# A GNN and attention kernel: ranking 240 non-loop edge columns instead of all 588, with one key one-hot made on ScalarE

## The chip, the cores and the metric

One core of a Trainium2 chip runs the whole program. The metric is device time in microseconds (us), the median of several runs. The engines are TensorE (PE, with its weight loads as PEld), VectorE (DVE), ScalarE (ACT), GpSimd (POOL) and SyncE (SP, which issues most DMAs). TensorE has two clock levels, 1.2 and 2.4 GHz; a granted clock of 1.00 in the profile is 2.4 GHz.

## The reference, cut to what matters

```python
src = concat([_s, _d, arange(50000)])     # 12,500 + 12,500 drawn edges, 50,000 self-loops
dst = concat([_d, _s, arange(50000)])     # then both sorted by dst: 75,000 edges
def gcn_norm(row, col):                   # row = src, col = dst
    deg  = segment_sum(ones, row)
    dinv = where(deg > 0, deg ** -0.5, 0)
    cdeg = segment_sum(dinv[row], col)
    cinv = where(cdeg > 0, cdeg ** -0.5, 0)
    return dinv[row] * cinv[col]
for W, b in three layers:
    val = gcn_norm(row, col)
    x = relu(segment_sum(val[:, None] * (x @ W)[col], row) + b)   # on layernorm(input), 50000 x 256
x = input + x
x = x + slice_attention(layernorm(x))     # 8 heads, 64 slices, then W_out
```

The edge list is the same for all layers, so the kernel sorts out once which edge adds which row to which node. One self-loop for each node, and some 195 other edges for each stretch of 588 edges, are what the edge list holds.

## The kernel before, in words

Nodes are cut into 391 tiles of 128. A node's tile is its number shifted right by 7, its lane the lowest 7 bits. The program is a row of phases with a barrier of all engines between them: weights, **edges**, **degrees**, the first projection with layer norm, then for each of three layers a general pass (skipped unless a flag is set) and a layer, then the slice attention and the writing back.

The **edge phase** is what the change rewrites. The 75,000 edges lie in SBUF as 128 partitions by `KE` = 588 columns, in the order of dst. After a setup on VectorE (integer shifts and masks give `src_tile`, `src_lane`, `other` = not a self-loop, and two numbers `key1` and `key2` that together encode dst and the rest of src), a loop takes one column of 128 edges at a time:

- VectorE makes `tile_hot` (128 x 391, a one-hot of the source tile, L552), GpSimd `lane_hot` (128 x 128, L440, from a copy of one column in `lane_col`, L438), ScalarE `other_hot` (`tile_hot` times `other`, L461) and `self_hot` (L464).
- TensorE adds `before_h` x `other_hot` into `ps_rank` (how many earlier edges have this source tile), and counts into `ps_deg` and `ps_self`.
- VectorE picks each edge's rank from `ps_rank` (L560, with an accumulator read behind it) and writes two one-hots of the rank, `rank_key1` and `rank_key2`, each times its key (L570, L572).
- TensorE completes `ps_rank` (`not_before_h`, then `ones_h` on the next column) and adds both keys into the slot tables `ps_key`. The last of these matmuls counts up `counted`, which frees the buffers.

`ps_rank` is two banks in turn, so the first matmul of column t+1 goes to the bank that column t-1 has finished. TensorE's order is `count(t)`, `finish(t-1)`, `count(t+1)`, `finish(t)` and so on. VectorE's is the rank of t, `tile_hot` of t+2, the keys of t. The one-hots have 4 buffers, the rank and key tiles 2. All loops are unrolled four times around a hardware loop.

After the loop VectorE copies the banks out, decodes the slots and sets `overflow_i` if a tile has more than 128 non-loop edges. With the flag set, the general pass of each layer (L1077) walks all 588 columns with indirect DMAs; without it the layers use the 391 x 128 slots. The **degree phase** behind it takes roots on ScalarE and VectorE and sums `dinv` in a second loop of 391 columns.

Of the kernel before, what the change touches and what calls it, by code (L numbers as in the profile page):

```python
# [22 lines left out]
PAD = 1 << 16  # L23
EPS = 1e-5
# [116 lines left out]
def gnn_ffn(nc, x, src, dst, gw, gb, W_fx, b_fx, W_x, b_x, W_slice, b_slice, W_q, W_k, W_v,  # L141
# [14 lines left out]
    EFULL, EREST = E // KE, E % KE  # L156
    LAYERS = len(gw)
# [16 lines left out]
    with ctx:  # L174
# [71 lines left out]
        src_f = sb("src_f", [P, KE])  # L246
        dst_f = sb("dst_f", [P, KE])
        other = sb("other", [P, KE])
# [133 lines left out]
        with Phase(nc) as c:  # L382
            slot_keys = [sb(f"slot_keys{i}", [P, NT], c=c) for i in range(2)]
            deg = sb("deg", [P, NT], c=c)
            src_tile = sb("src_tile", [P, KE], c=c)
            src_lane = sb("src_lane", [P, KE], c=c)
            own_edge = sb("own_edge", [P, KE], c=c)
            key1 = sb("key1", [P, KE], c=c)
            key2 = sb("key2", [P, KE], c=c)
            scratch_i = sb("scratch_i", [P, KE], I32, c)  # L390
            scratch_f = sb("scratch_f", [P, KE], c=c)
            tile_hot = sb("tile_hot", [P, 4, NT], FP16, c)
            lane_hot = sb("lane_hot", [P, 4, P], FP16, c)
            self_hot = sb("self_hot", [P, 4, P], FP16, c)
            other_hot = sb("other_hot", [P, 4, NT], FP16, c)
            lane_col = sb("lane_col", [P, 4], c=c)
            rank = sb("rank", [P, 2], c=c)
# [4 lines left out]
            most = sb("most", [P, 1], c=c)  # L402
            dec = [sb(f"dec{i}", [P, NT], I32, c) for i in range(3)]
# [5 lines left out]
            ps_self = ps("ps_self", [P, NT], c=c)  # L409
            ps_key = [ps(f"ps_key{i}", [P, NT], c=c) for i in range(2)]  # L410

            cleared = sem("edges_cleared", c)
            edges_in = sem("edges_in", c)
            split = sem("edges_split", c)
# [3 lines left out]
            self_hot_made = sem("self_hot_made", c)  # L418
            other_hot_made = sem("other_hot_made", c)
            ranked = sem("prefix_in_psum", c)  # L420
            rank_read = sem("rank_read", c)
            keys_made = sem("rank_keys_made", c)
# [4 lines left out]
            with nc.Block() as block:  # L427
                @block.gpsimd
                def _(pool):
# [3 lines left out]
                    for t in steps(pool, 0, KE, 4):  # L433
# [34 lines left out]
                def _(pe):  # L468
# [20 lines left out]
                    def finish(t):  # L489
# [4 lines left out]
                        if t.plus(1).exists():  # L494
                            q1 = t.plus(1).slot(4)
                            add(ps_rank[b], ones_h[:], other_hot[:, q1, :])
# [1451 lines left out]
```

## Time and profile before

| what | us |
|---|---|
| median of 3 runs (5434.17 to 5437.68) | 5434.55 |
| the profiled execution, its own time | 5435.84 |
| its span | 5434.1 |
| busy in the span: PE / DVE / ACT / POOL | 5116.3 / 4072.6 / 2994.7 / 2529.7 |

The profile shows one execution. The engines' busy shares are means over phases that have different limits, so a change to one phase is read from that phase's own stretch: the windows view gives each engine's busy time there, the view by lines the duration of one instruction, and the timeline the distance from one start to the next. A duration is longer than the distance between two starts where instructions overlap in an engine.

### The profile page before, as it was taken

Reading aid. Unit: us, or ns where it says so; the run is one execution under the profiler, and the core shown is the slowest. Engines: PE = TensorE matmul, PEld = TensorE weight load, DVE = VectorE, ACT = ScalarE, POOL = GpSimd, SP = SyncE. Lnnn points to the kernel's source line nnn. Section 1 sums busy time; section 2 is a strip of 40 time slices with the busy share of each in tenths; the row PEclk is TensorE's granted clock in tenths of the full one; section 3 lists DMA queues with packets and bytes.
Section 4 is the critical chain, followed back from the end, with each engine's and each line's share of the span. In section 5 each row is a group of like instructions: output and inputs, shape, how many; then the busy total and the mean of one; then the engine's idle time right before and its main releaser. Section 6 shows DMA issues by size and latency. Waiting matters only on the chain. (4 is left out here: it accounts for less than half of the span.)

```text
span 5434.1 us, 147440 instructions
## 1 busy us (share of the span) xinstructions
PE 5116.3 (94%) x29364; PEld 4028.2 (74%) x29364; DVE 4072.6 (75%) x12972; ACT 2994.7 (55%) x11153; POOL 2529.7 (47%) x4455
## 2 busy tenths in 40 slices
PE   5999986777998999989999899999999999799999
PEld 2444442225887888878888688888888888699999
DVE  5999996667774666656666688888888888577777
ACT  2777763334664333333333688888888888233333
POOL 2666657884223666656666444444444444000000
PEclk9999998998999999999999899999999999799999
DMA  0000002224775777767777455555555555388888
GB/s 25 0 0 0 0 0 63 60 60 154 242 242 176 209 207 206 207 179 207 206 208 204 148 175 176 174 174 175 173 175 175 174 174 172 128 284 283 283 283 266
DMA packets 788408, 875.74 MB, mean 161 GB/s; under 512 B 103448, under 2 KB 656177, under 8 KB 788356
## 3 DMA queue, kind: packets, MB, share of 16 engines
q1 hardware_dynamic: 680436, 746.75, 43.3%
q0 software_dynamic: 56304, 77.18, 6.4%
q10 hardware_dynamic: 51616, 51.26, 2.8%
q8 instruction: 16, 0.26, 0.0%
q14 instruction: 36, 0.29, 0.0%
HBM read 592.60 MB, written 358.90 MB: 175 GB/s over the span
## 5 line engine op out<-in xcount | busy, mean ns | idle before, releaser
L1261 POOL DMA_INDIRECT others<-features,row x782 | 789.5, 1010 | 403.8 <-issue 198.8
L1651 ACT ACTIVATE ex<-ps_log,nmx 128x64 f32<-128x64 f32 x3128 | 934.7, 325 | 49.1 <-DVE nmx L1594 1.3
L1346 ACT ACTIVATE hT<-ps_sum,gbT 128x128 f32<-128x128 f32 x1564 | 489.8, 364 | 787.9 <-PE ps_sum L1285 745.2
L1295 PE MATMUL ps_out<-gw_sb,hT 128*128 128x256 f32 x3128 | 805.6, 380 | 0.0
L1525 PE MATMUL ps_tok<-xn,w 128*128 128x257 f32 x3128 | 741.6, 380 | 0.6 <-DVE w L1607 0.6
L1651 ACT ACTIVATION_READ_ACCUMULATOR ex<-ps_log,nmx 128x1 f32 x3128 | 680.3, 217 | 0.0
L1329 DVE TENSOR_SCALAR y<-ps_out,cinv 128x256 f32<-128x256 f32 x782 | 378.0, 483 | 399.9 <-PE ps_out L1295 395.3
L1525 PEld LDWEIGHTS ps_tok<-xn,w 128*128 128x128 f32 x3128 | 593.6, 190 | 84.2 <-DVE w L1607 1.3
L1285 PE MATMUL ps_sum<-pick,others 128*128 128x128 f32 x3128 | 569.7, 277 | 9.6 <-DMA others<-features,row 9.6
L1295 PEld LDWEIGHTS ps_out<-gw_sb,hT 128*128 128x128 f32 x3128 | 535.8, 191 | 40.9 <-issue 0.4
L1474 POOL DMA_INDIRECT others<-features,row x391 | 434.5, 1111 | 177.5 <-POOL row L1191 87.2
L1884 ACT ACTIVATE o_wT_high<-o_psT 128x512 fp32r<-128x512 f32 x391 | 234.4, 599 | 511.9 <-PE o_psT L1861 511.9
L1285 PEld LDWEIGHTS ps_sum<-pick,others 128*128 128x128 f32 x3128 | 485.3, 195 | 32.5 <-DMA others<-features,row 10.8
L1072 PE MATMUL o_ps<-mix_high,o_wT_high 128*128 128x256 f32 x1564 | 472.0, 302 | 0.0
L1281 PE MATMUL ps_sum<-ident,scaled_own 128*128 128x128 f32 x1564 | 439.6, 281 | 27.3 <-DVE scaled_own L1321 27.0
L461 ACT ACTIVATE other_hot<-tile_hot,other 128x391 f16<-128x391 f16 x588 | 365.7, 622 | 176.9 <-DVE tile_hot L552 176.9
L1594 DVE TENSOR_REDUCE nmx<-ps_log 128x8 f32<-128x512 f32 x391 | 270.4, 691 | 234.1 <-PE ps_log L1074 234.1
L1073 PE MATMUL o_ps<-mix_low,o_wT_high 128*128 128x256 f32 x1564 | 437.2, 280 | 0.0
L1074 PE MATMUL o_ps<-mix_high,o_wT_low 128*128 128x256 f32 x1564 | 437.2, 280 | 0.0
L733 PE MATMUL ps_sum<-hot_tile,hot_lane 128*128 128x391 f32 x782 | 327.5, 527 | 101.4 <-DVE hot_tile L821 82.2
L1896 DVE TENSOR_TENSOR o_wT_low<-o_psT,o_wT_high 128x512 fp32r<-128x512 f32 x391 | 270.3, 691 | 201.4 <-ACT o_wT_high L1884 201.4
L440 POOL TENSOR_SCALAR lane_hot<-iota,lane_col 128x128 f16<-128x128 f32 x588 | 354.3, 603 | 119.1 <-POOL lane_col L438 119.1
(278 smaller groups left out, 12569.1 us busy)
## 6 DMA issues: line engine op xcount, KB each, us to landing
own<-features SPq DMA_DIRECT2D x1173, 128.0 KB
features<-y SPq DMA_DIRECT2D x782, 128.0 KB
slice_weights<-w SPq DMA_DIRECT2D x391, 256.0 KB, 2.1
o_w<-slice_weights SPq DMA_DIRECT2D x195, 512.0 KB
x_rows<-y SPq DMA_DIRECT2D x391, 128.0 KB, 3.1
xres<-in_x SPq DMA_DIRECT2D x390, 128.0 KB, 2.7
o_x<-x_rows SPq DMA_DIRECT2D x195, 256.0 KB
out<-o_o SPq DMA_DIRECT2D x195, 256.0 KB
```

The costliest lines, as they stand in the source:

```text
L1072: nc.tensor.matmul(out, high, right[0], start=start, stop=False)
L1073: nc.tensor.matmul(out, high, right[1], start=False, stop=False)
L1074: return nc.tensor.matmul(out, low, right[0], start=False, stop=stop)
L1261: nc.gpsimd.indirect_dma_start(out=others[b][:], out_offset=None, in_=source[0:NT * P, :], in_offset=bass.IndirectOffsetOnAxis(ap=row[:, r ...
L1281: nc.tensor.matmul(ps_sum[q][:, part], scaled_own[:, q, part], ident[:], is_transpose=True, start=True, stop=False)
L1285: last = nc.tensor.matmul(ps_sum[q][:, part], others[o][:, part], pick[:, q, :], start=False, stop=True)
L1295: last = nc.tensor.matmul(ps_out[b], hT[:, q, f * P:(f + 1) * P], k["w"][:, f, :], start=(f == 0), stop=(f == FC - 1))
L1329: V.tensor_scalar(y[:, q, :], ps_out[b], k["cinv"][:, bass.ds(t.n, 1)], None, ALU.mult).then_inc(y_done, 1)
L1346: last = nc.scalar.activation(hT[:, q, part], ps_sum[q][:, part], ACT.Relu, bias=k["bT"][:, f:f + 1])
L1474: nc.gpsimd.indirect_dma_start(out=others[b][:], out_offset=None, in_=source[0:NT * P, :], in_offset=bass.IndirectOffsetOnAxis(ap=row[:, r ...
L1525: last = nc.tensor.matmul(ps_tok[i], w[0:n, q, i * P:(i + 1) * P], xn[0:n, t.slot(X), :], start=first, stop=final, skip_group_check=True)
L1651: nc.scalar.activation(ex[:, b, part], ps_log[b][:, part], ACT.Exp, bias=nmx[:, b, h:h + 1], accum_out=tot[:, b, h:h + 1]).then_inc(exp_do ...
```

## The change

Self-loops no longer pass through the column loop. In the setup the first self-loop of each node is recognised with a running maximum (a scan in each partition, two small TensorE matmuls to carry it over partitions, and another scan). The other edges are packed into one 32-bit number each. 30 rounds of an instruction that finds the 8 largest of 588 and one that replaces them pull up to `KC` = 240 such numbers out of each partition, and `src_tile`, `src_lane`, `key1`, `key2` are decoded from these, now 240 wide. The loop then runs over 240 columns. `other_hot`, `self_hot` and `ps_self` are gone; the degrees get the self-loop added later. The one-hot `rank_key1` moves to ScalarE in two steps: the squared distance of each position to the rank (Square), then Relu of key1 minus key1 times that. Flags are set as well if the self-loops are not exactly 50,000 or if a partition holds more than 240 other edges; a degree pass for that case is added in the degree phase. In the inputs of the reference (seed 0) the fullest partition has 216 other edges and there are exactly 50,000 first self-loops.

The core of the diff:

```diff
+                    for r in range(KC // 8):
+                        top = best[:, 8 * r:8 * r + 8]
+                        ch.link(V.max(top, packed[:]))
+                        ch.link(V.match_replace(packed[:], top, packed[:], NOTHING))
...
                 @block.scalar
                 def _(act):
                     act.wait_ge(split, 1)
-                    for t in steps(act, 0, KE, 4):
-                        b = t.slot(4)
-                        if t.reused(4):
-                            act.wait_ge(counted, t.plus(-3).n)
-                        act.wait_ge(tile_hot_made, t.n + 1)
-                        nc.scalar.activation(other_hot[:, b, :], tile_hot[:, b, :], ACT.Copy,
-                                             scale=other[:, bass.ds(t.n, 1)]).then_inc(other_hot_made, 1)
-                        act.wait_ge(lane_hot_made, t.n + 1)
-                        nc.scalar.activation(self_hot[:, b, :], lane_hot[:, b, :], ACT.Copy,
-                                             scale=own_edge[:, bass.ds(t.n, 1)]).then_inc(self_hot_made, 1)
+                    for t in steps(act, 0, KC, 4):
+
+                        b = t.slot(2)
+                        act.wait_ge(rank_read, t.n + 1)
+                        nc.scalar.activation(apart[:, b, :], iota_h[:, :P], ACT.Square,
+                                             bias=minus_rank[:, b:b + 1]).then_inc(apart_made, 1)
+                        act.wait_ge(apart_made, t.n + 1)
+                        if t.reused(2):
+                            act.wait_ge(counted, t.plus(-1).n)
+                        nc.scalar.activation(rank_key1[:, b, :], apart[:, b, :], ACT.Relu,
+                                             bias=key1[:, bass.ds(t.n, 1)],
+                                             scale=minus_key1[:, bass.ds(t.n, 1)]).then_inc(key1_made, 1)
...
-                        pe.wait_ge(keys_made, (t.n + 1) * 2)
-                        add(ps_key[0], rank_key1[:, b, :], tile_hot[:, q, :])
-                        add(ps_key[1], rank_key2[:, b, :], tile_hot[:, q, :]).then_inc(counted, 1)
+                        pe.wait_ge(key2_made, t.n + 1)
+                        add(ps_key[1], rank_key2[:, b, :], tile_hot[:, q, :])
+                        pe.wait_ge(key1_made, t.n + 1)
+                        add(ps_key[0], rank_key1[:, b, :], tile_hot[:, q, :]).then_inc(counted, 1)
...
                 @block.scalar
                 def _(act):
+                    act.wait_ge(deg_ready, 1)
                     nc.scalar.activation(root[:], dinv[:], ACT.Sqrt).then_inc(rooted, 1)
```

TensorE in the hardware loop of the edge phase, before: `count` of one column (first three matmuls), then `finish` of the column before it. The suffix of a name is the number of the phase.

```order
L476 MATMUL ps_rank1_2<-other_hot_2,before_h 128x391
L476 MATMUL ps_deg_2<-tile_hot_2,lane_hot_2 128x391
L476 MATMUL ps_self_2<-tile_hot_2,self_hot_2 128x391
L492 REGISTER_ALU
L476 MATMUL ps_rank0_2<-other_hot_2,not_before_h 128x391
L476 MATMUL ps_rank0_2<-other_hot_2,ones_h 128x391
L497 REGISTER_ALU
L476 MATMUL ps_key0_2<-tile_hot_2,rank_key1_2 128x391
L476 MATMUL ps_key1_2<-tile_hot_2,rank_key2_2 128x391
```

The same place now:

```order
L512 MATMUL ps_rank1_2<-tile_hot_2,before_h 128x391
L512 MATMUL ps_deg_2<-tile_hot_2,lane_hot_2 128x391
L525 REGISTER_ALU
L512 MATMUL ps_rank0_2<-tile_hot_2,not_before_h 128x391
L512 MATMUL ps_rank0_2<-tile_hot_2,ones_h 128x391
L512 MATMUL ps_key1_2<-tile_hot_2,rank_key2_2 128x391
L512 MATMUL ps_key0_2<-tile_hot_2,rank_key1_2 128x391
```

Six matmuls stand in place of seven, and the one that needs `rank_key1` is now the last of its column.

ScalarE ahead of and in its loop, now (two columns; `minus_rank` is what VectorE has just picked):

```order
L488 ACTIVATE apart_2<-iota_h,minus_rank_2 128x128
L493 ACTIVATE rank_key1_2<-apart_2,key1_2,minus_key1_2 128x128
L73 UNCONDITIONAL_BRANCH
L73 ISA
L488 ACTIVATE apart_2<-iota_h,minus_rank_2 128x128
L492 REGISTER_ALU
L493 ISA
L493 ACTIVATE rank_key1_2<-apart_2,key1_2,minus_key1_2 128x128
```

ScalarE has moved from a place ahead of the rank to one behind it.

VectorE, one column in its loop, before:

```order
L560 ISA picked_2,rank_2<-ps_rank1_2,tile_hot_2 128x391
L560 ISA rank_2 128x1
L552 ISA
L552 TENSOR_SCALAR tile_hot_2<-iota_h,src_tile_2 128x391
L570 ISA
L570 TENSOR_SCALAR rank_key1_2<-iota_h,rank_2,key1_2 128x128
L572 REGISTER_ALU
L572 TENSOR_SCALAR rank_key2_2<-iota_h,rank_2,key2_2 128x128
```

and now:

```order
L649 ISA picked_2,minus_rank_2<-ps_rank1_2,tile_hot_2 128x391
L649 ISA minus_rank_2 128x1
L639 ISA
L639 TENSOR_SCALAR tile_hot_2<-iota_h,src_tile_2 128x391
L659 ISA
L659 TENSOR_SCALAR rank_key2_2<-minus_iota_h_2,minus_rank_2,key2_2 128x128
```

One TENSOR_SCALAR of each column has left VectorE.

## Rows read from the trace of the kernel before

**Rows 1.** Windows view: start:end and length in us, busy us (instructions), granted clock.
```profile
200.00:400.00 200.00, 200.00 (x1157) 93.27 (x1156) 198.30 (x827) 150.57 (x330) 132.11 (x331) 1.00 0.00 0
...
798.00:836.00 38.00, 5.56 (x18) 1.93 (x15) 26.81 (x69) 2.00 (x3) 3.14 (x8) 0.59 0.09 33
...
900.00:1200.00 300.00, 228.73 (x549) 87.50 (x550) 193.52 (x891) 110.05 (x274) 244.52 (x549) 1.00 0.23 60
```

**Rows 2.** View by lines, 0 to 1400 us: busy us, mean ns, idle before.
```profile
L560 DVE CUSTOM_DVE_ANT_0 picked<-ps_rank,tile_hot 128x391 f32<-128x391 f32 x588 | 327.7, 557 | 9.5 <-PE ps_rank L476 3.5
...
L464 ACT ACTIVATE self_hot<-lane_hot,own_edge 128x128 f16<-128x128 f16 x588 | 226.7, 386 | 0.0
```

**Rows 3.** The edge loop's timeline: start, duration, engine; one VectorE column, then the next.
```profile
401.52 0.56 DVE L560 CUSTOM_DVE_ANT_0 picked<-ps_rank,tile_hot 128x391 f32<-128x391 f32 x1
...
402.02 0.08 DVE L560 DVE_READ_ACCUMULATOR2_ANT rank<- 128x1 f32 x1
402.02 0.32 DVE L552 TENSOR_SCALAR tile_hot<-iota_h,src_tile 128x391 f16<-128x391 f16 x1
...
402.25 0.31 DVE L570 TENSOR_SCALAR rank_key<-iota_h,rank,key 128x128 f16<-128x128 f16 x1
...
402.46 0.62 ACT L461 ACTIVATE other_hot<-tile_hot,other 128x391 f16<-128x391 f16 x1 [0.38 <-DVE tile_hot L552]
...
402.70 0.56 DVE L560 CUSTOM_DVE_ANT_0 picked<-ps_rank,tile_hot 128x391 f32<-128x391 f32 x1
```

**Rows 4.** Timeline: hand-offs from TensorE to VectorE, and matmuls one behind another.
```profile
87.87 0.49 PE L476 MATMUL ps_rank<-other_hot,before_h 128*128 128x391 f16 x1
88.20 0.33 PE L476 MATMUL ps_deg<-tile_hot,lane_hot 128*128 128x391 f16 x1
...
88.37 0.33 PE L476 MATMUL ps_self<-tile_hot,self_hot 128*128 128x391 f16 x1
...
88.51 0.56 DVE L560 CUSTOM_DVE_ANT_0 picked<-ps_rank,tile_hot 128x391 f32<-128x391 f32 x1 [0.98 <-PE ps_rank L476]
```

**Rows 5.** The view of tile rank_key: first and last start of its instructions.
```profile
L570 DVE TENSOR_SCALAR rank_key<-iota_h,rank,key x588: 294/302/315, 85.8 to 798.2; 128x128 f16<-128x128 f16 x196
```

**Rows 6.** Timeline of the setup on VectorE, up to the first one-hot.
```profile
69.14 0.47 DVE L522 CAST dst_f<-dst_i 128x588 f32<-128x588 int32 x1
69.64 0.77 DVE L523 TENSOR_TENSOR other<-src_f,dst_f 128x588 f32<-128x588 f32 x1
...
81.93 0.55 DVE L552 TENSOR_SCALAR tile_hot<-iota_h,src_tile 128x391 f16<-128x391 f16 x2
```

**Rows 7.** Timeline, GpSimd at the loop's start, where nothing holds it, and ScalarE's table load.
```profile
82.33 1.28 ACT L461 ACT_TABLE_LOAD   x1 [82.33 <-DVE tile_hot L552]
...
83.10 0.18 POOL L438 COPY lane_col<-src_lane 128x1 f32<-128x1 f32 x1
...
83.48 0.60 POOL L440 TENSOR_SCALAR lane_hot<-iota,lane_col 128x128 f16<-128x128 f32 x1 [0.20 <-POOL lane_col L438]
...
84.03 0.19 POOL L438 COPY lane_col<-src_lane 128x1 f32<-128x1 f32 x1
```

**Rows 8.** View by lines, ScalarE: an activation with two pointer operands, in the last layer.
```profile
L1641 ACT ACTIVATE xn<-y,shift,rstd 128x256 f32<-128x256 f32 x391 | 249.7, 639 | 30.1 <-DVE shift L1581 30.1
```

**Rows 9.** Timeline behind the loop: bank copies, decoding, and the start of the degree phase.
```profile
800.35 0.57 DVE L583 COPY deg<-ps_deg 128x391 f32<-128x391 f32 x1 [1.60 <-PE ps_key L508]
...
805.00 0.36 DVE L593 TENSOR_SCALAR fb<-slot_keys 128x391 f32<-128x391 f32 x1
...
820.29 2.60 DVE L755 RECIPROCAL raised<-root 128x391 f32<-128x391 f32 x1 [1.39 <-ACT root L705]
...
826.25 0.29 DVE L766 COPY by_tile<-ps_t 128x128 f32<-128x128 f32 x1 [0.57 <-PE ps_t L726]
...
834.56 0.35 DVE L793 SCALAR_TENSOR_TENSOR picked_dinv<-iota,slot_node,near 128x128 f32<-128x128 f32 x1 [3.40 <-DMA near<-dinv_rows]
```

**Rows 10.** The page, costliest groups: GpSimd's indirect DMAs in the first two layers.
```profile
L1261 POOL DMA_INDIRECT others<-features,row x782 | 789.5, 1010 | 403.8 <-issue 198.8
```

More of the change, by code:

```diff
@@ L23 @@
 PAD = 1 << 16
+NOTHING = -3e38
 EPS = 1e-5
@@ L156, in gnn_ffn @@
     EFULL, EREST = E // KE, E % KE
+    KC = 240
+    assert N <= 50176 and KC % 8 == 0
     LAYERS = len(gw)
@@ L245, in gnn_ffn @@
         dst_i = sb("dst_i", [P, KE], I32)
-        src_f = sb("src_f", [P, KE])
-        dst_f = sb("dst_f", [P, KE])
-        other = sb("other", [P, KE])
+        clipped_src = sb("clipped_src", [P, KE])
+        edge = sb("edge", [P, KE])
+        deg = sb("deg", [P, NT])
         overflow_i = sb("overflow_i", [P, 1], I32)
@@ L510, in _ @@
                     last.then_inc(swept, 1)
+                    pe.wait_ge(tallied, 1)
+                    nc.tensor.matmul(ps_small[:, 0:2], ones[:], totals[:], start=True, stop=True).then_inc(totalled, 1)
                 @block.vector
@@ L540, in _ @@
-                    ch.count += 2
-                    ch.wait()
-                    ch.link(V.tensor_copy(src_i[:], src_f[:]))
-                    V.tensor_copy(dst_i[:], dst_f[:]).then_inc(split, 1)
+                    ch.mark(V.tensor_copy(src_f[:], src_i[:]))
+                    ch.mark(V.tensor_copy(dst_f[:], dst_i[:]))
+                    ch.link(V.memset(seen_before[:], 0.0))
+                    ch.mark(V.tensor_scalar(edge[:], src_f[:], float(PAD), None, ALU.is_lt))
+                    ch.link(V.tensor_tensor(own_edge[:], src_f[:], dst_f[:], ALU.is_equal))
@@ new lines, in _ @@
+                    ch.link(V.tensor_tensor(regular[:, 1:KE], node_seen[:, 1:KE], packed[:, 1:KE], ALU.is_gt))
+                    ch.mark(V.tensor_reduce(tally[:, 0:1], regular[:], AX.X, ALU.add))
+                    ch.link(V.tensor_tensor(other[:], edge[:], regular[:], ALU.subtract))
+                    ch.mark(V.tensor_reduce(tally[:, 1:2], other[:], AX.X, ALU.add))
+                    bits = packed[:].bitcast(I32)
+                    ch.link(V.tensor_scalar(scratch_i[:], dst_i[:], 256, None, ALU.add))
@@ L569, in slot_keys_of @@
                             dve.wait_ge(counted, t.plus(-1).n)
-                        V.tensor_scalar(rank_key1[:, b, :], iota_h[:, :P], rank[:, b:b + 1],
-                                        key1[:, bass.ds(t.n, 1)], ALU.is_equal, ALU.mult).then_inc(keys_made, 1)
-                        V.tensor_scalar(rank_key2[:, b, :], iota_h[:, :P], rank[:, b:b + 1],
-                                        key2[:, bass.ds(t.n, 1)], ALU.is_equal, ALU.mult).then_inc(keys_made, 1)
-                    for t in steps(dve, -2, KE, 4, end=KE, ahead=2):
+                        V.tensor_scalar(rank_key2[:, b, :], minus_iota_h[:], minus_rank[:, b:b + 1],
+                                        key2[:, bass.ds(t.n, 1)], ALU.is_equal, ALU.mult).then_inc(key2_made, 1)
+                    dve.wait_ge(split, 1)
+                    for t in steps(dve, -2, KC, 4, end=KC, ahead=2):
                         at(t, 0, ranks)
@@ L829, in _ @@
                         dve.wait_ge(cdone, 1)
-                    ends = ch.count + ch.base
                     V.tensor_scalar(mask[:], sums[:], 0.0, None, ALU.is_gt).then_inc(maskd, 1)
```

283 lines of the change are left out of this document (196 added, 87 removed).

## The prediction

> **What bounds the kernel now.** The change touches the edge phase and the start of the degree phase, so I read those stretches, not the page's busy shares. The edge loop's first one-hot starts at 81.93 us [rows 6] and the first bank is copied out at 800.35 us [rows 9]: 718.4 us, 13% of the span. In the windows view the reader sees 198.3 of 200 us busy on DVE, with the clock at 1.00 [rows 1]; PE also reads 200.0, but matmuls overlap, so for PE the distance between starts counts. That is 0.165 us (88.20 to 88.37 [rows 4], where the print rounds), seven to a column: 1.155 us. For DVE the timeline gives 0.50 (rank), 0.23 (`tile_hot`), and 0.45 for the two keys, 0.22 each: 1.18 us from rank to rank [rows 3]. The mean is (798.2 - 85.8) / 587 = 1.214 us a column [rows 5]; the rest is the turn of the loop, once in four columns. DVE waited only 9.5 us in 588 columns [rows 2]. So DVE bounds the loop, and PE is 0.06 behind it.
>
> **The loop after.** Columns fall from 588 to 240. What does one cost? Four bounds compete.
> - DVE loses one key: 1.214 - 0.22 = 1.00 us.
> - PE: six matmuls, 6 x 0.165 = 0.99 us.
> - POOL, where nothing holds it, starts a column at 83.10 and the next at 84.03: 0.93 us [rows 7].
> - A new chain. `rank_key1` is made behind the rank, PE waits for it with the last matmul of column t-1, and right behind stands the first matmul of column t+1, whose result DVE needs for its next rank but one. From the rank's start at t-1 to the rank's start at t+1: 0.57 until the accumulator read ends (402.02 + 0.08 - 401.52 = 0.58); DVE to ACT 0.12 (402.34 to 402.46) [rows 3]; Square of 128 elements 0.40 (0.386 for a copy of that shape with one pointer operand [rows 2]); the wait of ACT on itself, g, which no row shows: DVE needs 0.03 between linked instructions (69.14 + 0.47 to 69.64 [rows 6]), POOL 0.20 [rows 7], I take 0.08, nearer to DVE, the engine whose short instructions ACT's resemble most; Relu with two pointers 0.50; ACT to PE 0.07; one matmul spacing 0.165; and from a matmul's start to DVE 0.48 (a warm matmul's 0.33, plus 0.15 from 88.36 to 88.51 [rows 4]). Sum 2.385 us for two columns, 1.19 each. With g from 0.03 to 0.20 it is 1.17 to 1.25.
>
> Relu's 0.50 comes from a row with two pointers, 256 elements in 0.639 [rows 8]; less 128 elements at 0.9 ns it is 0.52, less 128 at 1.1 ns 0.50. The Trainium skill (ScalarE: Activation LUTs, What ACT_TABLE_LOAD costs) gives 186 ns plus 0.833 ns for an element, and 93 ns for each pointer: 0.386 for Square, as [rows 2] has it for one pointer, and 0.479 for Relu. By it a column would be 0.01 shorter.
>
> So the chain, not an engine, is latest: 1.19, plus 0.01 for loop turns that hit it, 1.20. What this hides: `lane_hot` has four buffers and needs 0.98 us (0.18, 0.20 and 0.60 [rows 7]) from the moment one is free, with more than two columns of time for it; without that cover it would be some 1.2 us a column too. The added wait of DVE's rank on `apart_made` of column t-2 has gone by long before; behind it stand `tile_hot` and `rank_key2`, so it would cost directly if not. With the first columns at the lower clock, ScalarE's table load of 1.28 us (on the path before too [rows 7]) and the end, I add 6 us: 240 x 1.20 + 6 = 294, against 718.4. **Gain 424 us.** Bounds: 1.00 a column gives 472, 1.25 gives 412.
>
> **Setup.** Before: 68.6 to 81.93, 13.3 us. Prices from start to start: one-input instructions at 588 wide 0.50, two-input ones 0.77 + 0.03 = 0.80 [rows 6]. At 391 wide a one-input one is 0.36 + 0.04 = 0.40 [rows 9], so it falls by 0.5 ns an element, a two-input one by twice that: at 240 wide 0.32 and 0.45.
> - Up to the scan: 3 x 0.50, 3 x 0.80 and small ones, 4.0. Scan over 588: 0.80 if it streams as an addition does, 3.9 at the rate of the reciprocal (2.60 for 391 [rows 9]); I take 1.3.
> - Two trips over PE at 0.57 idle each ([rows 9], the copy at 826.25), with their copies and the small scan: 2.0.
> - Telling regular from other: 0.56 + 4 x 0.80 + 0.2 = 4.0. Packing: 5 x 0.50 + 4 x 0.80 = 5.7.
> - Extraction: 30 rounds of a maximum and a replacement over 588. No row shows either. The nearest is the two-input instruction that passes 588 elements at one a cycle: 0.80. The replacement first takes in eight values, so 0.95. 30 x 1.75 = **52.5 us**. Lower end: both at 0.50, 30 us. Upper end: both at the reciprocal's rate, 30 x 7.8 = 234 us. I stay by the first row, since a compare is as simple as an addition.
> - Decoding and clipping: 19 x 0.32, 5 x 0.45, 5 x 0.50 and small ones, 11.5.
>
> Together 81.0, so 67.7 more than before. All of it is exposed: every instruction is linked to the one before it and PE, ACT and POOL wait for `split`. The Trainium skill (VectorE: DVE Perf Modes, First, the fixed hardware budget) has the eight maxima found by eight comparators in one pass; it would speak for the 0.80.
>
> **Behind the loop.** One bank copy (0.48) and five 391-wide instructions (5 x 0.40) go. Four 391-wide ones (2 x 0.40, 2 x 0.60), five of one or two elements (some 0.19 each) and a trip over PE (0.6) come: +1.0 us. In the degree phase two instructions (0.8), the flag read ahead and the later start of ScalarE's table load (1.28, before hidden behind DVE's end of phase) come on the path: +2.5 us. Four 588-wide instructions go there, but they lay beside the DMA that DVE then waits 3.40 us for [rows 9]: nothing gained. The slot loop, the projection and the layers keep their instructions, and SP and POOL their queues.
>
> **Sum.** -424 + 67.7 + 1.0 + 2.5 = -352.8. On the profiled execution's 5435.84 that is 5083; it lies 1.3 us above the median, so I predict 5082 us.
>
> **Rivals.**
> 1. The chain is shorter than it reads, since matmul ends are modelled, and DVE and PE are the bound at 1.00 a column. 48 us less: 5034. For it: 0.15 and 0.07 are hand-offs read from ends that a model gives. Against: two activations in a row are 0.9 us by themselves.
> 2. Extraction is dearer: two cycles an element, 1.40 and 1.55 instead of 0.80 and 0.95: 36 us more, 5118. For it: neither has a row, and the reciprocal shows that not all pass at one a cycle. Somewhat between also counts here.
> 3. PE's clock falls in the loop. It waits on a chain, 0.99 of 1.20 us in use. At 1.2 GHz a matmul is 0.33 apart, a column 1.98: 187 us more, 5269. Against: in the slot loop the clock stays at 1.00 with 76% of the time busy [rows 1]; it fell to 0.59 only where PE had next to nothing to do (798 to 836).
> 4. Slower: Square and Relu need different tables and ScalarE loads one ahead of each. A load is 1.28 us [rows 7]; ACT would need 0.40 + 0.50 + 2.56, 3.46 us a column: 240 x 3.46 + 6 = 836 instead of 294, so 5624. It turns to the slower side from 2.67 us a column ((718.4 - 6 - 71.2) / 240). Against: in the built order one load stands ahead of ScalarE's loop and none in it. The Trainium skill (ScalarE: Activation LUTs, Table sets: the hidden batching unit) says that a switch costs 2.7 us and that relu is in every set; by this too there is none.
> 5. The change does not do what it says: the flag comes up, by a wrong count. Then each layer walks 588 columns with three indirect DMAs each: 3 x 588 x 3 x 1.01 us = 5.3 ms more at least [rows 10]. Against: 216 of 240 at most, and a count of 50,000.
>
> The move of one key alone is worth little: with both keys on DVE a column would be DVE's 1.214, so it brings 240 x 0.014 = 3 us. The Trainium skill (ScalarE: Activation LUTs, Rules for kernel authors) puts relu, add and multiply on VectorE; the rows make it a draw here, since VectorE is what fills up and ScalarE is idle, but its chain takes the gain.
>
> **How the numbers follow.** Forecast 0.61, with its own range from 5060 to 5105 (0.05 us a column and a fifth of the extraction either way); rival 1 0.14; rival 2 0.19; rival 3 0.03; rival 4 0.01; rival 5 0.02. The range takes in rivals 1 and 2: 5030 to 5130. A measurement here tells 0.2%, 11 us, from no change. All but rivals 4 and 5 are faster by more: 0.97; same 0.01, for a sum of errors; slower 0.02.
>
> **What would show it.** Right: rank to rank on DVE at 1.17 to 1.25 us, DVE idle some 0.2 us a column with PE as the releaser, PE's key matmul waiting for ScalarE's `rank_key1`; MAX and its replacement at 0.8 to 0.95 us each; 60 instructions in about 52 us; the first bank copy near 443 us instead of 800. Wrong: a column near 1.00 with ACT never waited for (rival 1), MAX over 1.2 us (rival 2), a clock near 0.5 in the loop (rival 3).

## The result, and the profile after

The changed kernel takes 5073.66 us (median of 4 runs, 5071.54 to 5077.77), the kernel before 5436.11 us (median of 4, 5434.17 to 5439.51): a ratio of 0.9334, with a 95% interval from 0.9317 to 0.935. That is 362.5 us less. The profiled execution is 5073.97 us by itself, with a span of 5072.2 us, 361.9 less than the span before. By stages, each from its first instruction to the first of the next:

| stage | before, us | after, us | difference | the prediction's |
|---|---|---|---|---|
| start, to the setup | 68.64 | 69.57 | +0.93 | 0 |
| setup, to the first `tile_hot` | 13.29 | 77.41 | +64.1 | +67.7 |
| column loop, to the first bank copy | 718.42 | 302.97 | -415.5 | -424 |
| behind the loop, to the degree phase | 18.16 | 19.23 | +1.07 | +1.0 |
| degree phase, to the first `picked_dinv` | 16.05 | 17.60 | +1.55 | +2.5 |
| slot loop and projection | 888.2 | 888.0 | -0.2 | 0 |
| first two layers | 1288.3 | 1272.5 | -15.8 | 0 |
| last layer and slices | 1696.6 | 1692.1 | -4.5 | 0 |
| writing back | 726.4 | 732.8 | +6.4 | 0 |

The first five rows, the start and the stages that the change touches, give -347.8 us, and the last four, which it leaves alone, -14.1.

**The loop, by windows.** After: start:end and length in us, then busy us (instructions) of PE, PEld, DVE, ACT, POOL, the granted clock, DMA share, GB/s. It answers to the first of [rows 1].
```profile
150.00:250.00 100.00, 93.67 (x479) 43.93 (x477) 83.21 (x319) 72.56 (x161) 63.37 (x160) 1.00 0.00 0
```
Before, DVE was busy 198.3 of 200 us. Now it is busy 83 of 100, PE 94, ACT 73 and POOL 63, at full clock: no engine is full. That points to a chain, which the experiments test. (100 us now hold some 80 columns, 161 activations at two each.)

**Its rate.** After, the view of the tile `rank_key`, the instruction on ScalarE: duration in ns (least, median, most), then first and last start. It answers to [rows 5].
```profile
L493 ACT ACTIVATE rank_key<-apart,key,minus_key x240: 492/493/495, 151.7 to 448.2; 128x128 f16<-128x128 f32 x120
```
(448.2 - 151.7) / 239 = 1.2406 us a column, against 1.2134 before. A column has become slightly dearer, though each engine has less to do in one.

**The chain.** After, the timeline of two columns, and of the turn of the loop that follows: start, duration, engine, line. It answers to [rows 3].
```profile
300.76 0.56 DVE L649 CUSTOM_DVE_ANT_0 picked<-ps_rank,tile_hot 128x391 f32<-128x391 f32 x1 [0.28 <-PE ps_rank L512]
...
301.26 0.08 DVE L649 DVE_READ_ACCUMULATOR2_ANT minus_rank<- 128x1 f32 x1
...
301.37 0.40 ACT L488 ACTIVATE apart<-iota_h,minus_rank 128x128 f32<-128x128 f16 x1 [0.20 <-DVE minus_rank L649]
...
301.92 0.49 ACT L493 ACTIVATE rank_key<-apart,key,minus_key 128x128 f16<-128x128 f32 x1
...
302.47 0.10 PEld L512 LDWEIGHTS ps_key<-tile_hot,rank_key 128*128 128x128 f16 x1 [0.47 <-ACT rank_key L493]
...
302.65 0.33 PE L512 MATMUL ps_rank<-tile_hot,before_h 128*128 128x391 f16 x1
...
303.11 0.57 DVE L649 CUSTOM_DVE_ANT_0 picked<-ps_rank,tile_hot 128x391 f32<-128x391 f32 x1 [0.20 <-issue]
...
303.75 0.33 PE L512 MATMUL ps_rank<-tile_hot,before_h 128*128 128x391 f16 x1
...
304.41 0.57 DVE L649 CUSTOM_DVE_ANT_0 picked<-ps_rank,tile_hot 128x391 f32<-128x391 f32 x1 [0.26 <-ACT apart L488]
...
304.81 0.10 PEld L512 LDWEIGHTS ps_key<-tile_hot,rank_key 128*128 128x128 f16 x1 [0.47 <-ACT rank_key L493]
...
305.27 0.34 PE L512 MATMUL ps_rank<-tile_hot,before_h 128*128 128x391 f16 x1
...
305.65 0.49 ACT L493 ACTIVATE rank_key<-apart,key,minus_key 128x128 f16<-128x128 f32 x1 [0.23 <-ACT apart L488]
...
305.75 0.57 DVE L649 CUSTOM_DVE_ANT_0 picked<-ps_rank,tile_hot 128x391 f32<-128x391 f32 x1 [0.28 <-PE ps_rank L512]
```
The rank at 300.76 ends with its accumulator read at 301.34. Square follows at 301.37 and ends at 301.77, Relu stands from 301.92 to 302.41, and only at 302.47 can PE load `rank_key1` as weights. Behind that comes the next column's first matmul, at 302.65, and its result frees the rank at 303.11. The chain of the prediction is there link by link, 2.35 us for two columns. Where it binds is said by the waits.

**Who waits for whom.** After, the view of waits from 152 to 448 us: us in all, times, longest.
```profile
PEld ps_key L512 <- ACT rank_key L493: 93.5, 237, 1.5
...
ACT apart L488 <- DVE minus_rank L649: 40.2, 175, 0.5
...
DVE picked L649 <- PE ps_rank L512: 18.5, 62, 1.6
DVE picked L649 <- ACT apart L488: 14.6, 55, 0.3
...
DVE picked L649 <- issue: 11.9, 59, 0.3
```
In 237 of 240 columns PE's weight load waits for `rank_key1`, 0.39 us each time. (The matmuls lose less, about 1.24 - 6 x 0.165 = 0.25 us a column, since the loads run ahead of them.) DVE's own waits, 45 us, come in three sorts, each about 60 times, which is once for each turn of a loop unrolled four times. The pattern of rank starts is 300.76, 301.86, 303.11, 304.41, 305.75, and repeats. Even and odd columns form a chain each, and both lose the same at the turn. On the one, PE's next matmul starts 0.46 behind the load of `rank_key1` (304.81 to 305.27) instead of 0.18 (302.47 to 302.65). On the other, the rank starts 0.66 behind its matmul (303.75 to 304.41) instead of 0.46, and Relu stands 0.23 behind Square instead of 0.15. Each comes to 0.28 us in four columns. The one put down to `apart` is not a true wait for that tile: it comes once in four columns, and its Square (of two columns before) was over long before DVE started.

**The loop's edge.** After, the timeline of ScalarE where the loop starts, in code that is written out ahead of the hardware loop:
```profile
149.97 1.28 ACT L488 ACT_TABLE_LOAD   x1 [149.97 <-DVE minus_rank L649]
151.26 0.40 ACT L488 ACTIVATE apart<-iota_h,minus_rank 128x128 f32<-128x128 f16 x1
151.69 0.49 ACT L493 ACTIVATE rank_key<-apart,key,minus_key 128x128 f16<-128x128 f32 x1
```
One table load for both functions, as the built order had it. Between Square and Relu lie 0.03 us here, in each of the four columns that are written out, and 0.15 in the hardware loop above (301.77 to 301.92).

**The setup.** After, the timeline on DVE. It answers to [rows 6].
```profile
73.36 1.38 DVE L564 TENSOR_TENSOR_SCAN most_seen<-node_seen 128x588 f32<-128x588 f32 x1
...
75.42 0.28 DVE L567 COPY seen_row<-ps_small 1x128 f32<-1x128 f32 x1 [0.68 <-PE ps_small L500]
...
86.07 0.77 DVE L596 MAX8 best<-packed 128x8 f32<-128x588 f32 x1
...
86.88 0.09 DVE L597 MATCH_VALUE_LOAD packed<-best,packed 128x8 f32 x1
86.95 0.75 DVE L597 MATCH_REPLACE8 packed<-best,packed 128x588 f32<-128x588 f32 x1
87.74 0.77 DVE L596 MAX8 best<-packed 128x8 f32<-128x588 f32 x1
...
136.34 0.28 DVE L600 TENSOR_SCALAR real<-best 128x240 f32<-128x240 f32 x1
...
146.98 0.56 DVE L639 TENSOR_SCALAR tile_hot<-iota_h,src_tile 128x391 f16<-128x391 f16 x2
```
A round is 87.74 - 86.07 = 1.67 us, and 30 of them, 86.07 to 136.34, take 50.3 us. Both instructions pass 588 elements in the time of a two-input one (0.77 [rows 6]). The scan takes 1.38, between the two ends of the prediction. Everything else stands still meanwhile, as it must.

**Behind the loop.** After, the timeline of DVE and ScalarE. It answers to [rows 9].
```profile
449.95 0.56 DVE L671 COPY deg<-ps_deg 128x391 f32<-128x391 f32 x1 [1.88 <-PE ps_key L542]
...
452.48 0.16 DVE L678 TENSOR_SCALAR bad<-ps_small 128x1 f32<-128x1 f32 x1 [0.48 <-PE ps_small L546]
...
469.09 1.28 ACT L810 ACT_TABLE_LOAD   x1 [20.40 <-PEq L126]
...
471.81 0.53 ACT L810 ACTIVATE root<-dinv 128x391 f32<-128x391 f32 x1 [1.44 <-DVE dinv L883]
...
486.78 0.37 DVE L926 SCALAR_TENSOR_TENSOR picked_dinv<-iota,slot_node,near 128x128 f32<-128x128 f32 x1 [5.67 <-DMA near<-dinv_rows]
```
The loop's first bank copy is at 449.95 us instead of 800.35. The table load of the degree phase did not stand behind the new wait on `deg_ready`: it ran as soon as the phase began, and ScalarE then stood idle for 1.44 us until `dinv` was there. DVE's wait for the DMA grew from 3.40 to 5.67 us; its own 588-wide instructions ahead of it are gone, and as the prediction said, nothing was gained by that.

### The profile page after: what moved, and what is told of

Same layout as the page of the kernel before. It is cut to its first block and busy times, and to the rows that moved or that the text cites. A ratio compares the mean times of both kernels' runs of the same rounds, so it can differ in the third digit from the quotient of the medians.

```text
span 5072.2 us, 131276 instructions
## 1 busy us (share of the span) xinstructions
PE 4672.0 (92%) x26692; PEld 3837.2 (76%) x26692; DVE 3680.6 (73%) x11118; ACT 2666.9 (53%) x10457; POOL 2241.1 (44%) x3759
## 5 line engine op out<-in xcount | busy, mean ns | idle before, releaser
L1604 POOL TENSOR_TENSOR ve<-mv,eps 128x1 f32<-128x1 f32 x391 | 70.7, 181 | 684.3 <-DVE mv L1718 682.5
L1163 PE MATMUL ln_ps_out<-gw_sb,ln_xnT 128*128 128x256 f32 x1564 | 372.0, 381 | 0.0
```

## The experiments

"Again" below is the changed kernel itself, run in the same session as the three experiments that follow it. The kernel before gave 5436.1 us in the session of the result and from 5431.6 to 5433.8 in the three of the experiments. Totals of the experiments' sessions therefore differ by about 2 us, and the result's by up to 4.5; for the loop, the stretch from the first `tile_hot` to the first bank copy is compared, which repeats within 0.5 us for the same kernel.

**Again.** No edit.

> The changed kernel as it stands, to see what moves from one execution to the next. All theories: the column loop again 303 us (1.24 us a column), extraction 50.3 us. In the first profiled execution the stages that the change does not touch (from the second loop on) were 14 us shorter than before. If that is scatter of single executions, these stages will differ from the first profile by several us; if it belongs to the kernel, the two graph layers take 1272 us again within 3 us.

5066.6 us (5062.78 to 5069.9), ratio 0.933 (0.9315 to 0.9346). The loop took 302.9 us at 1.2406 a column, the same rate as in the result. The first two layers took 1264.2 us, 8 less than in the first run of the same kernel: the total is scattered by code that no one touched, the loop is not.

**Both keys on VectorE.** The part of the change that moves `rank_key1` to ScalarE, undone; all else stays.
```diff
-                        nc.scalar.activation(apart[:, b, :], iota_h[:, :P], ACT.Square,
-                                             bias=minus_rank[:, b:b + 1]).then_inc(apart_made, 1)
...
-                        nc.scalar.activation(rank_key1[:, b, :], apart[:, b, :], ACT.Relu,
-                                             bias=key1[:, bass.ds(t.n, 1)],
-                                             scale=minus_key1[:, bass.ds(t.n, 1)]).then_inc(key1_made, 1)
...
-                        if t.reused(2):
-                            dve.wait_ge(apart_made, t.plus(-1).n)
...
+                        V.tensor_scalar(rank_key1[:, b, :], minus_iota_h[:], minus_rank[:, b:b + 1],
+                                        key1[:, bass.ds(t.n, 1)], ALU.is_equal, ALU.mult).then_inc(key1_made, 1)
```

> rank_key1 back on VectorE behind rank_key2, nothing on ScalarE in the loop; 240 columns as in the change. Theory (the chain over ScalarE sets a column, VectorE no longer does): VectorE's sum bounds again, 1.21 us a column as before the change, 240 x 0.03 = 6 us less than the changed kernel: 5067. Rival (VectorE still bounds the changed loop, and a key costs it 0.22): 240 x 0.22 = 53 us more: 5127.

5055.09 us (5053.25 to 5058.61), ratio 0.9309 (0.9293 to 0.9324). The loop took 292.2 us, at 1.2025 a column. Its DVE timeline:
```profile
300.01 0.56 DVE L635 CUSTOM_DVE_ANT_0 picked<-ps_rank,tile_hot 128x391 f32<-128x391 f32 x1
300.50 0.09 DVE L635 DVE_READ_ACCUMULATOR2_ANT minus_rank<- 128x1 f32 x1
300.50 0.32 DVE L627 TENSOR_SCALAR tile_hot<-iota_h,src_tile 128x391 f16<-128x391 f16 x1
300.73 0.31 DVE L645 TENSOR_SCALAR rank_key<-minus_iota_h,minus_rank,key 128x128 f16<-128x128 f16 x1
300.95 0.31 DVE L647 TENSOR_SCALAR rank_key<-minus_iota_h,minus_rank,key 128x128 f16<-128x128 f16 x1
301.17 0.56 DVE L635 CUSTOM_DVE_ANT_0 picked<-ps_rank,tile_hot 128x391 f32<-128x391 f32 x1
```
DVE has no idle time at all: 1.16 us a column, and 1.32 at the turn (301.17 to the next at 302.49). So the half of the change that was to relieve DVE costs 11.5 us against "again", and the two ranges do not touch. 10.7 of them are the loop's. The direction was expected and the amount was not: VectorE's column is 1.2025, not 1.21.

**216 columns.** The cap on other edges set to what this edge list needs.
```diff
-    KC = 240
+    KC = 216
```

> KC = 216 in place of 240: 27 rounds of extraction and 216 columns, which is just what the fullest partition needs. Theory (everything in proportion): 24 x 1.24 = 30 us less in the loop, 3 x 1.68 = 5 us less in the extraction, 1 us in the decoding, 5038. Rival (fixed parts hide in the loop's 303 us and the slope is VectorE's or TensorE's 1.0): 24 us less in the loop, 5044.

5031.38 us (5029.11 to 5033.07), ratio 0.9263 (0.9247 to 0.9278); 35.2 less than "again". The loop took 275.0 us (27.9 less for 24 columns), the setup 72.0 (5.4 less for three rounds and narrower decoding). So a column is worth 1.16 us here, a little less than the 1.24 of the changed kernel (the rate within this loop is 1.2493), and a round its 1.67.

**One more step on ScalarE.** A copy between Square and Relu, which lengthens the chain. (The new tile `apart2` and its semaphore are left out here.)
```diff
                         act.wait_ge(apart_made, t.n + 1)
+                        nc.scalar.activation(apart2[:, b, :], apart[:, b, :], ACT.Copy).then_inc(again_made, 1)
+                        act.wait_ge(again_made, t.n + 1)
...
-                        nc.scalar.activation(rank_key1[:, b, :], apart[:, b, :], ACT.Relu,
+                        nc.scalar.activation(rank_key1[:, b, :], apart2[:, b, :], ACT.Relu,
```

> One more ScalarE copy of the squared distances (128 x 128) stands between Square and Relu, linked like these. Theory (a chain of two columns through ScalarE): its 0.37 us and a gap of 0.15 us, 0.52, come once in two columns: 1.24 + 0.26 = 1.50 us a column, 240 x 0.26 = 62 us more, 5136. Rival A (ScalarE's own time bounds a column): 0.52 more a column, 125 us more, 5199. Rival B (TensorE or VectorE bounds): no change within 5 us.

5107.19 us (5106.59 to 5108.18), ratio 0.9403 (0.9388 to 0.9419); the loop took 344.1 us, at (490.7 - 153.4) / 239 = 1.4113 a column, 0.171 more. Its ScalarE timeline:
```profile
306.48 0.40 ACT L490 ACTIVATE apart<-iota_h,minus_rank 128x128 f32<-128x128 f16 x1
306.91 0.31 ACT L493 ACTIVATE apart<-apart 128x128 f32<-128x128 f32 x1
...
307.37 0.49 ACT L497 ACTIVATE rank_key<-apart,key,minus_key 128x128 f16<-128x128 f32 x1
...
307.76 0.39 ACT L490 ACTIVATE apart<-iota_h,minus_rank 128x128 f32<-128x128 f16 x1
```
and, of its waits from 155 to 490 us:
```profile
ACT apart L490 <- DVE minus_rank L653: 0.5, 2, 0.3
```
The copy adds 0.31, and 0.03 ahead of it: 0.34. Half of that is 0.17, the measured 0.171. That fits a chain that spans two columns: were ScalarE waited for in every column anew, a column would have grown by the whole 0.34. But the copy also comes close to filling ScalarE. Its wait for the rank fell from 40.2 us to 0.5, and where nothing else holds it, its three instructions start 0.43, 0.46 and 0.39 apart (306.48 to 307.76), 1.28 us a column, or some 1.30 with a turn's 0.08. The measured 1.41 is 0.11 above that, so ScalarE's own time alone does not set it, yet the margin is thinner than the halving makes it look. The stronger witnesses are the shortened chain and PE's changed order, below. The row also shows where a gap comes from: 0.03 ahead of the copy, whose operands have fixed addresses, and 0.15 ahead of Relu (307.22 to 307.37), whose pointers move with the column. The amount expected (0.26) was too high because the copy was priced at 0.37 with a gap of 0.15 and takes 0.31 with 0.03; the halving was right.

**Relu without its pointers.** The key left out, so that Relu has one pointer operand, and one with a fixed address.
```diff
-                                             bias=key1[:, bass.ds(t.n, 1)],
-                                             scale=minus_key1[:, bass.ds(t.n, 1)]).then_inc(key1_made, 1)
+                                             bias=ones[:, 0:1],
+                                             scale=-1.0).then_inc(key1_made, 1)
```

> Leaves out the key in rank_key1: Relu gets the constant scale -1 and a constant bias operand of 1 in place of the two columns of key1 and minus_key1. Slot contents are therefore other ones; only the column loop is to be read. Theory (chain): Relu 0.40 in place of 0.49 and the register instructions ahead of it gone, gap 0.03 to 0.10 in place of 0.15 to 0.24; 0.2 us off a chain of two columns, 1.24 - 0.10 = 1.14 us a column, loop 279 us. Rival (the gap between Square and Relu is the semaphore's own latency): only Relu's 0.09 goes, 1.20 us a column. Rival B (not the chain): 1.24 as it was.

5048.52 us (a single run), the loop 283.9 us. The view of the tile, and two rows of ScalarE's timeline:
```profile
L493 ACT ACTIVATE rank_key<-apart,ones x240: 401/402/403, 152.3 to 429.9; 128x128 f16<-128x128 f32 x120
```
```profile
302.86 0.40 ACT L488 ACTIVATE apart<-iota_h,minus_rank 128x128 f32<-128x128 f16 x1 [0.17 <-DVE minus_rank L649]
303.29 0.40 ACT L493 ACTIVATE rank_key<-apart,ones 128x128 f16<-128x128 f32 x1
```
(429.9 - 152.3) / 239 = 1.1615 a column, 0.079 less. Relu fell from 493 to 402 ns, and the gap ahead of it from 0.17 to 0.075 in the mean of four columns (0.11, 0.12, 0.03, 0.04). Together 0.19 us for two columns, of which 0.158 (twice 0.079) came through. Half of it per column is again what a chain over two columns gives, and here ScalarE has only been relieved. The gap is not the price of the semaphore wait, which is still there in each column: more than half of it goes with the operands whose column number is worked out in a register. The written-out columns of the changed kernel say the same, with both pointers and fixed addresses: 0.03. What holds Relu 0.11 in two columns of four here is open. The Trainium skill (ScalarE: Activation LUTs, What ACT_TABLE_LOAD costs) puts 93 ns on a pointer operand; 493 against 402 is 91 for one, and the trace agrees.

**The keys one column later.** What the chain suggests: PE adds the keys of column t-2, not of t-1, ahead of the first matmul of column t+1. This needs deeper buffers (8 and 4 instead of 4 and 2) and loops unrolled eight times.
```diff
                     def finish(t):
...
+                    def keys(t):
...
                         pe.wait_ge(key2_made, t.n + 1)
...
-                    for t in steps(pe, 0, KC + 1, 4, end=KC, behind=1):
+                    for t in steps(pe, 0, KC + 2, 8, end=KC, behind=2, buffers=8):
                         at(t, 0, count)
...
                         at(t, -1, finish)
+                        at(t, -2, keys)
```

> TensorE adds the two keys of a column one column later (count(t), the rank bank of t-1, then the keys of t-2), so that the first matmul of column t+1 no longer stands behind ScalarE's key of column t-1. Buffers 8 for tile_hot and lane_hot, 4 for the keys, the loop unrolled eight times. Theory (chain by TensorE's order): a column falls to the engines' own sums, VectorE 1.00 and TensorE 0.99, with the loop's turn 1.00 to 1.05: 240 x 0.21 = 50 us less, 5023. Rival (ScalarE's or GpSimd's own time bounds): within 0.05 of 1.24.

5026.26 us (5023.71 to 5027.48), ratio 0.9249 (0.9234 to 0.9265). The loop took 247.3 us. The view of the tile, windows (columns as above), and DVE's timeline:
```profile
L493 ACT ACTIVATE rank_key<-apart,key,minus_key x240: 492/493/496, 151.1 to 392.0; 128x128 f16<-128x128 f32 x120
```
```profile
200.00:300.00 100.00, 100.00 (x597) 56.04 (x596) 97.04 (x400) 79.44 (x200) 77.82 (x199) 1.00 0.00 0
```
```profile
302.10 0.55 DVE L654 CUSTOM_DVE_ANT_0 picked<-ps_rank,tile_hot 128x391 f32<-128x391 f32 x1
...
303.39 0.57 DVE L654 CUSTOM_DVE_ANT_0 picked<-ps_rank,tile_hot 128x391 f32<-128x391 f32 x1 [0.25 <-ACT apart L488]
304.35 0.56 DVE L654 CUSTOM_DVE_ANT_0 picked<-ps_rank,tile_hot 128x391 f32<-128x391 f32 x1
```
(392.0 - 151.1) / 239 = 1.008 us a column, PE at 100 and DVE at 97 of 100 us. That is the bound of both engines that the prediction worked out, 0.99 and 1.00. The instructions and their durations are those of the changed kernel; PE's order, the buffers and the unrolling differ. The total is 40.3 us below "again" and the loop 55.6: the first two layers took 1279.4 us, 15.2 more, and keep that much of it back. The wait "for `apart`" is still named here, once in about eight columns (25 times), though `apart` has four buffers now and four columns pass before one is reused. So the wait is not for that tile, and goes with DVE's own turn of the loop.

**The same depth, the change's order.** The control: buffers and unrolling as in the last one, the keys where the change has them (`behind=1`, no `keys(t)` of its own).

> The control for keys_later: the same buffers and the eight-fold unrolling, but TensorE's order as in the changed kernel. Theory (the order makes the chain, depth does not help): 1.24 less what fewer loop turns save, 1.20 to 1.24 us a column, 5065 to 5074. Rival (short buffers were the limit, the wait on counted or apart_made): it falls to 1.0 to 1.05 like keys_later, 5023.

5077.19 us (5075.19 to 5079.97), ratio 0.9343 (0.9328 to 0.9359). The loop took 299.2 us:
```profile
L493 ACT ACTIVATE rank_key<-apart,key,minus_key x240: 492/493/496, 150.0 to 442.7; 128x128 f16<-128x128 f32 x120
```
1.2247 a column. So the depth alone gives 3.7 us of loop, and PE's order 51.9 (50.9 in the totals, 5077.19 to 5026.26, both of one session): the chain is what paced the loop, and it is broken by the order of two matmuls. Half as many turns should have saved 0.036 us a column at 0.29 each and saved 0.016: a turn costs more here, 8 x 1.2247 - 4 x 2.35 = 0.40. The total is 10.6 us above "again" nevertheless, because the first two layers took 1282.7 us, 18.5 more.

**The kernel before, with 240 columns.** The loop of the kernel before, cut to its first 240 columns on every engine (VectorE's line is shown), which leaves the other edges out.
```diff
-                    for t in steps(dve, -2, KE, 4, end=KE, ahead=2):
+                    for t in steps(dve, -2, 240, 4, end=240, ahead=2):
```

> The kernel before with its column loop cut to 240 of the 588 columns; the other edges are left out, so only the edge phase is to be read. All theories of the gain that put it to fewer columns: from 718.4 us to 240 x 1.214 + 6 = 297 us, and the setup stays at 13.3. That is the gain of the columns without extraction and without ScalarE's key. Rival (part of the gain came from the six matmuls or the shorter decode): the loop would stay above 303 us.

5011.57 us (a single run); the loop took 296.3 us, at 1.2142 a column. The old body over 240 columns is 6.7 us faster than the new one. All of the loop's gain comes from there being fewer columns, and the new body gave a little of it back.

**Extraction in halves.** In this edge list neither half of a partition's 588 numbers holds more than 120 other edges. Fifteen rounds over each half, then, instead of thirty over the whole.
```diff
-                        ch.link(V.max(top, packed[:]))
-                        ch.link(V.match_replace(packed[:], top, packed[:], NOTHING))
+                        half = packed[:, 0:KE // 2] if r < KC // 16 else packed[:, KE // 2:KE]
+                        ch.link(V.max(top, half))
+                        ch.link(V.match_replace(half, top, half, NOTHING))
```

> The extraction takes each partition's 588 edges as two halves of 294, 15 rounds each (the fullest half has 115 other edges of 120). Theory (maximum and replacement stream one element a cycle over a fixed part: 0.77 us at 588, so about 0.47 at 294): 30 rounds at 1.07 in place of 1.68, 18 us less than the changed kernel, extraction 32 us. Rival (a fixed cost of the instructions dominates): under 9 us less.

5045.91 us (5044.65 to 5047.51), ratio 0.9288 (0.9274 to 0.9303).
```profile
L597 DVE MAX8 best<-packed x30: 467/467/469, 85.5 to 116.3; 128x8 f32<-128x294 f32 x30
```
```profile
L598 DVE MATCH_REPLACE8 packed<-best,packed x30: 448/449/451, 86.1 to 116.9; 128x294 f32<-128x294 f32 x30
```
The extraction took 31.9 us instead of 50.3. From 588 to 294 elements MAX8 falls from 774 to 467 ns, 1.04 ns an element, so it streams, and the prediction's second rival is out.

**The best version.** Keys one column later, and 216 columns.

> keys_later with KC = 216: both gains together. Each is priced in its own kernel: 24 columns at 1.008 us (the rate of keys_later), three rounds at 1.68 and 1 us of decoding off keys_later's 5026: 4996. If the two did not add up, it would stay above 5005.

4993.0 us (4992.15 to 4995.68, 5 runs) against 5432.13 (9 runs), ratio 0.9194 (0.9181 to 0.9206). The loop took 222.9 us at 1.0065 a column. It is 74 us faster than "again", and faster than both kernels. Halving the extraction on top of it was not tried.

**The layers that nothing touched.** Two single runs ask where the 14 us of the result come from: 24 tiny memsets on GpSimd ahead of its loop, which move its code, and the kernel before once more.
```diff
+                    for i in range(24):
+                        nc.gpsimd.memset(aside[:, i:i + 1], 0.0)
```

> The changed kernel with 24 tiny memsets on GpSimd ahead of the edge loop, in time in which it waits anyway, so that all its later code lies at other addresses. The two graph layers took 1288 and 1286 us in two kernels with the old edge phase, 1263 to 1273 in six with the new one, 1279 and 1283 in the two with eight-fold unrolling. If the place of GpSimd's code makes this, they move by 10 us or more from 1264 to 1273 here; if not, they stay in that band.

> The kernel before as it stands. All theories: edge loop 718 us. If the graph layers' 1288 us belongs to this kernel, they take 1285 to 1291 again; if it was scatter, they fall into the band from 1263 to 1283.

5063.19 us and 5432.48 us. The first two layers took 1263.6 and 1286.7 us. They lie at 1285.7 to 1288.3 in the three runs of the old one (that with 240 columns among them), 1277.4 to 1282.7 in the three new ones that are unrolled eight times, and 1263.5 to 1272.5 in the eight profiles of those unrolled four times. That makes three groups of kernels, but from few profiles: the changed kernel alone spans 1264.2 to 1272.5, more than the 4.9 between two of the groups. The medians bear them out: against "again", `eight_deep` and `keys_later` lose 14 and 15 us outside the loop, of which the session explains 2. It is not the number of columns (the old kernel with 240 has 1285.7), nor the place of GpSimd's code as far as 24 instructions move it. GpSimd's indirect DMA of these layers (out<-in, count, busy us, mean ns, idle before), in "again", where [rows 10] has 789.5, 1010 and 403.8:
```profile
L1403 POOL DMA_INDIRECT others<-features,row x782 | 806.2, 1031 | 364.3 <-PE ps_sum L1427 185.5
```
and in the version with the keys later:
```profile
L1408 POOL DMA_INDIRECT others<-features,row x782 | 791.1, 1012 | 394.7 <-issue 184.4
```
The faster one has longer instructions and less idle time. The cause is left open.

## Why the prediction was right

5082 was predicted, 5073.7 measured, within the range and within the forecast's own (5060 to 5105). Its sum was -352.8, that of the spans -361.9. The 9.1 us between them are the remainder of larger errors of both signs: the loop +8.5, the setup -3.6, the start +0.9, the degree phase -1.0, behind the loop +0.1, the stages left alone -14.1. That the total came so near is luck in part: a loop that was priced too low met stages that nobody had priced.

- **What bounds the loop: right.** The forecast was that "the chain, not an engine, is latest". PE waited for ScalarE in 237 columns, the shortened Relu and the added copy came through by half, and the loop fell to 1.008 once PE's order was changed, where the same buffers with the old order stayed at 1.2247. Rival 1 (1.00 a column, 5034) named the bound that stands behind the chain, and was wrong here since the chain is real.
- **The chain's length: right as a sum, its terms less so.** 2.385 predicted for two columns, 2.35 measured without a turn. DVE to ACT took 0.03 where 0.12 was taken, the wait of ACT on itself 0.15 where 0.08 was, Relu 0.493 (0.50), the matmul to DVE 0.46 (0.48). The row from DVE to ACT came from an activation that had been waiting on another tile, not on an accumulator read. The Trainium skill's figures (ScalarE: Activation LUTs, What ACT_TABLE_LOAD costs), from which the prediction worked out an estimate of 0.479 for Relu, came 0.014 below the measured 0.493; the 0.50 from rows was 0.007 above.
- **The mis-sized term: the turn of the loop.** "Plus 0.01 for loop turns that hit it" should have been 0.07. Four columns take 4.99 us (300.76 to 305.75) and two chains without a turn 4.70, so a turn costs 0.29. The turns of three engines strike: that of PE the chain of the even columns, those of DVE (0.20) and ACT (0.08) that of the odd ones, and each chain comes out 0.28 to 0.29 longer in four columns. The prediction gave no row for its 0.01. It had seen DVE alone lose 1.214 - 1.18 = 0.034 a column to its turn in the kernel before, and the engines of a chain turn each on its own. 240 x 0.06 is 14 us; the shorter chain gave back 240 x 0.0175, 4 us, and what is left is about the loop's +8.5.
- **The move of a key to ScalarE: wrong in sign.** It was priced at a gain of 3 us (1.214 against 1.20), and it costs 11.5. The number for DVE with both keys was too high (1.2025 with the change's other edits), and that for the chain too low by its turns. The Trainium skill's advice to keep relu, add and multiply on VectorE (ScalarE: Activation LUTs, Rules for kernel authors), which the prediction called a draw, was right for this kernel as it stands, though what decides is the chain. With PE's order changed and the key on ScalarE a column took 1.008 us, below the 1.16 that VectorE with both keys needs for itself; no run has the changed order with both keys there.
- **The extraction: right.** 1.75 a round predicted, 1.67 measured; the neighbour row, a two-input instruction of that width, was the right one for both. Decoding took 10.6 for 11.5, the scan 1.38 for 1.3. Rivals 2 and 4 did not come: MAX8 is at 0.774, not 1.40, and there is one table load.
- **The clock: right.** 1.00 throughout the loop, with PE in a wait in every column. Rival 3 had no part. Neither did rival 5: the layers took no longer, so the flag was not set.
- **Degree phase: +1.55 for +2.5.** The table load was charged as 1.28 us on the path. It ran before `dinv` was there (469.09 us), and DVE's way to the root became the last.
- **Not in the prediction at all: 14 us in the stages left alone,** 4% of the gain, most of it in the first two layers. "Keep their instructions, and SP and POOL their queues" is true and is not the same as keeping their time. No row of the kernel before shows it.

## What to carry to other kernels

Before work is moved from a full engine to an idle one, the chain through both should be drawn. A third engine may wait for the moved result and, in the same queue behind it, hold what the full engine needs next. Then the length of the new path counts and not the idle engine's share: here two activations with their gap, 1.04 us, stand in for one instruction of 0.22. Then ask what in that queue stands behind the waiting instruction without needing it, and let it go first: here the order of two matmuls was worth 52 us of loop and the offload itself minus 11. On a chain over several engines, the turn of a hardware loop should be priced on each engine of it: here 0.29 us for every four columns, twice what the one full engine had lost before.

## What was unexpected of the hardware

- Between two dependent activations ScalarE waited 0.03 us in code that is written out, 0.15 us in the hardware loop with register-addressed operands, and 0.23 at the loop's turn. With fixed addresses in the loop it was 0.03 to 0.12.
- A running maximum over 588 elements took 1.38 us, while MAX8 and MATCH_REPLACE8 over the same width took 0.774 and 0.754. The eight values to be replaced were loaded in 0.09 us, which fits into the 0.11 between the end of the one (86.84) and the start of the other (86.95).
- The table load of the degree phase went ahead of the semaphore wait in front of its activation (469.09 us, with `dinv` 2.7 us away), but the one of the edge loop ran only once the first rank was there (149.97 us), on the path. Why they differ is open.
- The code of the first two layers, which is the same in all kernels, took from 1263.5 to 1288.3 us with the kernel around it; one kernel run twice differed by 8.3.
